# L1-distance attention: the split of 128 tiles between VectorE and ScalarE made to depend on the parity of the pair

## The chip, the core and the metric

One NeuronCore of a Trainium2 chip runs the whole program. The metric is device time in microseconds of one execution. TensorE is called PE in the rows (PEld is its weight load), VectorE DVE, ScalarE ACT, GpSimd POOL and SyncE SP. TensorE is granted one of two clocks, 1.2 or 2.4 GHz; PEclk 1.00 in a row is 2.4 GHz.

## What is computed

The program is an audio tower of five stages: a convolutional tokeniser, an attention by L1 distance, a routed feed-forward net, a causal attention, a mixture of experts. Only the second is touched. For each of 128 samples it does this (64-wide tokens, 128 tokens, 8 heads):

```python
v = (x @ wqv_w.T + wqv_b).reshape(b, t, 3 * h, d)
q, vf, vb = (v[:, :, :h], v[:, :, h:2 * h], v[:, :, 2 * h:])
k = x[:, :, None, :] * wk[None, None]
# a[b,s,t,h] = -sum_w |q[b,s,h,:] - k[b,t,h,:]| / sqrt(w)
a = _l1_scores(q, k)
a = jnp.concatenate([a, jnp.zeros((b, 1, t, h), a.dtype)], axis=1)
a = jax.nn.softmax(a, axis=1)[:, :t]
bf = jnp.einsum('bsdh,bshw->bdhw', a, vf)
bb = jnp.einsum('bdsh,bshw->bdhw', a, vb)
o = (bf + bb).sum(axis=2).reshape(b, t, d)
y = o * jax.nn.sigmoid(1.702 * o)
return x + y @ fanin_w.T + fanin_b
```

The sum over w of |q - k| for every query, key and head is nearly all of the work.

## The kernel before, in words

Two samples share the 128 partitions and are called a pair; there are 64 pairs. A pair `n` has the parity `j = n % 2`, by which its buffers (`xT`, `qs`, `nxh`) are chosen. `run` writes out pair 0 and then pairs 1 and 2, puts two pairs into one turn of a hardware loop (first an odd pair, then an even one), and writes out the last pairs again. What is called the loop's edge below lies between an even pair and the odd one after it.

For each of the 128 keys a tile of 128 x 1024 numbers (8 heads by 128 queries) is made from the queries. VectorE makes a tile as `max(q - k, 0)` (L927), ScalarE as `|q/2 - k/2|` (L967). The two differ by terms that are linear in q and k. These are added to the logits afterwards (L850) with the help of `terms`, `xterm`, `own_key` and `takes`, which say which keys VectorE made.

Four keys make a quad, so a pair has 32 quads, here q0 to q31 (`at` in the code). A quad's four tiles lie in one of `RING = 4` slots, so that both engines can be up to four quads ahead of TensorE; they wait on `used[m]` for the slot. VectorE makes the first `vector_keys(at)` tiles of a quad, ScalarE the others. Eight quads make a bank of PSUM (32 keys), so a pair has 4 banks. TensorE sums each quad's tiles over w with 8 matmuls (L997; each is two records in the trace, so a quad is 16 records).

The other work of a bank or pair is hung on fixed quads by `VECTOR_AT`, `SCALAR_AT`, `TENSOR_AT` and `BANK_AT`, and each engine goes through its list in order. The ones that matter here: VectorE does the logits of a bank (L850, 3 instructions) before its tiles of q12, q20, q28 and, for the last bank, q4 of the next pair. ScalarE's exponential (L944) follows before its tiles of q13, q21, q29 and q5; then come VectorE's sum (L857), reciprocal (L862), normalisation (L868) and transpose (L874), one quad after another. In q4 to q8 VectorE also has the terms of the new pair (L827 to L834) and two evacuations of v for the pair before (L841). TensorE makes v and the terms between q0 and q1, and the two products of attention with v (L1040, L1044; "attend" below) between q16 and q17, for the pair before.

Which quads give VectorE a third tile:

```python
THREE_AT = (1, 3)
return 3 if at % BANK_QUADS in THREE_AT else 2
```

Of the kernel before, what the change touches and what calls it, by code (L numbers as in the profile page):

```python
# [562 lines left out]
BANKS = TOK // BANK_KEYS  # L563
QUADS = 4
KEYS = 16
ROWS = 8
BANK_QUADS = BANK_KEYS // QUADS
PERIOD = TOK // QUADS
RING = 4
HP = HEADS // 4  # L570
TINY = 1e-30
FOLDS = 11
THREE_AT = (1, 3)

VECTOR_AT = dict(terms=5, v0=7, v1=9, gate=22, q=29, add=31)
SCALAR_AT = dict(gate=21)
# [1 line left out]
BANK_AT = dict(terms=12, exp=13, total=14, inverse=15, norm=16, turn=17)  # L578


def vector_keys(at):

    return 3 if at % BANK_QUADS in THREE_AT else 2


VECTOR_TILES = sum(vector_keys(at) for at in range(PERIOD))
SCALAR_TILES = TOK - VECTOR_TILES


def vector_made(at):  # L590

    return sum(vector_keys(a) for a in range(at + 1))


def scalar_made(at):

    return sum(QUADS - vector_keys(a) for a in range(at + 1))


def key_of(at, c):  # L600
# [33 lines left out]
def l1_attention(nc, A, h, PS, given, x_dram, half_dram):  # L634
# [8 lines left out]
    with ExitStack() as ctx:  # L643
        p = Part(nc, ctx, "l1")
# [5 lines left out]
        wall = p.sb("wall", [P, P])  # L650
        qsum = p.sb("qsum", [P, P])
        qsum_b = p.sb("qsum_b", [P, 1])
        own_key = p.sb("own_key", [P, QUADS, BANK_QUADS])
        xprod = p.sb("xprod", [P, BANKS, QUADS * BANK_QUADS])
        xterm = p.sb("xterm", [P, BANKS, QUADS])
        takes = p.sb("takes", [P, QUADS])
# [46 lines left out]
        with nc.Block() as block:  # L703
# [56 lines left out]
            def _(dve):  # L760
# [3 lines left out]
                for w, width in ((wk_rows, HEADS * D), (wk_cols, HEADS)):  # L764
# [21 lines left out]
                                        spread(wk_rows[:].rearrange("p (h w) -> p h w", h=HEADS), 2, 2),  # L786
                                        ALU.mult).then_inc(s.folded, 1)
                nc.vector.tensor_tensor(bq[:], bq[:], wk_cols[:], ALU.mult).then_inc(s.folded, 1)
                nc.vector.tensor_reduce(own_key[:, 0], ident[:].rearrange("p (v k) -> p k v", k=BANK_QUADS), AX.X, ALU.add)\
                    .then_inc(s.own_set, 1)  # L790
                dve.wait_ge(s.own_set, 1)
                nc.vector.tensor_reduce(takes[:, 2:3], own_key[:, 0, THREE_AT[0]:THREE_AT[1] + 1:2], AX.X, ALU.add)\
                    .then_inc(s.own_set, 1)
                dve.wait_ge(s.own_set, 2)
                nc.vector.tensor_copy(own_key[:, 1], own_key[:, 0]).then_inc(s.folded, 1)
                nc.vector.tensor_scalar(own_key[:, 2], own_key[:, 0], takes[:, 2:3], None, ALU.mult).then_inc(s.folded, 1)
                nc.vector.tensor_scalar(own_key[:, 3], own_key[:, 0], 0.0, None, ALU.mult).then_inc(s.folded, 1)
                absk = tiles[:, 0, 0, 0:HEADS]
                for b in range(2):
                    for h2 in range(HP):  # L800
# [19 lines left out]
                        PS[:, 4:6, :].rearrange("p a (h t) -> p (a h) t", t=T), spread(bq[:], 2, T), ALU.add)\  # L820
                            .then_inc(s.q, 1)

                def take_terms(n):
                    dve.wait_ge(s.terms_psum, n + 1)
                    dve.wait_ge(s.qsum, 2)
                    dve.wait_ge(s.logits, 3 * BANKS * n)
                    nc.vector.tensor_scalar(terms[:, 0], PS[:, 3, T:2 * T], qsum_b[:], None, ALU.add).then_inc(s.qterm, 1)  # L827
                    dve.wait_ge(s.qterm, n + 1)
                    nc.vector.tensor_scalar(terms[:, 1], terms[:, 0], takes[:, 2:3], None, ALU.mult).then_inc(s.terms, 1)
                    nc.vector.tensor_tensor(xprod[:], PS[:, 3, 2 * T:3 * T].rearrange("p (a k) -> p a k", a=BANKS),  # L830
                                            spread(own_key[:].rearrange("p c k -> p (c k)"), 1, BANKS), ALU.mult)\
                        .then_inc(s.xprod, 1)
                    dve.wait_ge(s.xprod, n + 1)
                    nc.vector.tensor_reduce(xterm[:].rearrange("p a c -> p (a c)"),  # L834
                                            xprod[:].rearrange("p a (c k) -> p (a c) k", k=BANK_QUADS), AX.X, ALU.add)\
                        .then_inc(s.xterm, 1)
# [54 lines left out]
                def step(at, prev, this, nxt):  # L891
                    due, bank = bank_due('terms', at, prev, this)
                    if due:
                        add_terms(due[0], bank)
                    due, bank = bank_due('total', at, prev, this)
                    if due:
                        total(due[0], bank)
                    due, bank = bank_due('inverse', at, prev, this)
                    if due:
                        inverse(due[0], bank)  # L900
                    due, bank = bank_due('norm', at, prev, this)
                    if due:
                        normalise(due[0], bank)
                    due, bank = bank_due('turn', at, prev, this)
                    if due:
                        turn(due[0], bank)
                    if nxt and at == VECTOR_AT['q']:
                        take_q(*nxt)
                    if this and at == VECTOR_AT['terms']:
                        take_terms(this[0])  # L910
                    if prev and at == VECTOR_AT['gate']:
                        gate(prev[0])
                    if prev and at == VECTOR_AT['add']:
                        add_up(prev[0])
                    if prev and at == VECTOR_AT['v0']:
                        take_v(prev[0], 0)
                    if prev and at == VECTOR_AT['v1']:
                        take_v(prev[0], 1)
                    if this:
                        n, j = this  # L920
                        m = at % RING
                        if at == 0:
                            dve.wait_ge(x_in[j], x_loads(n, j))
                        dve.wait_ge(used[m], BANK_QUADS * n + at // RING)
                        for c in range(vector_keys(at)):
                            key = key_of(at, c)
                            nc.vector.tensor_scalar(tiles[:, m, c, :], qs[:, j, :], xT[:, j, 0, key:key + 1], 0.0,  # L927
                                                    ALU.subtract, ALU.max).then_inc(s.tile_vector, 1)
# [5 lines left out]
            @block.scalar  # L934
            def _(act):
                act.wait_ge(s.zeroed, 4)
                nc.scalar.activation(warm[:], takes[:, 0:1], ACT.Exp).then_inc(s.warm, 1)

                def exponentials(n, bank):
                    g, slot = BANKS * n + bank, bank % 2  # L940
                    act.wait_ge(s.logits, 3 * (g + 1))
                    act.wait_ge(s.turned, count(g - 1))
                    act.wait_ge(s.spilled, count(16 * QUADS * (g - 1)))
                    nc.scalar.activation(a[:, slot, :, 0:T], PS[:, bank % 2, :].rearrange("p (c t) -> p c t", t=T), ACT.Exp)\  # L944
                        .then_inc(s.exp, 1)

                def gate_tanh(n):
                    act.wait_ge(s.o_psum, n + 1)
                    act.wait_ge(s.yT, n)
                    nc.scalar.activation(sig[:], PS[:, 3, 0:T], ACT.Tanh, scale=0.851).then_inc(s.sig, 1)  # L950

                def step(at, prev, this, nxt):
                    due, bank = bank_due('exp', at, prev, this)
                    if due:
                        exponentials(due[0], bank)
                    if prev and at == SCALAR_AT['gate']:
                        gate_tanh(prev[0])
                    if this:
                        n, j = this
                        m = at % RING  # L960
                        if at == 0:
                            act.wait_ge(x_in[j], x_loads(n, j))
                            act.wait_ge(s.q, n + 1)
                        act.wait_ge(used[m], BANK_QUADS * n + at // RING)
                        for c in range(vector_keys(at), QUADS):
                            key = key_of(at, c)
                            nc.scalar.activation(tiles[:, m, c, :], qs[:, j, :], ACT.Abs, scale=0.5,  # L967
                                                 bias=nxh[:, j, key:key + 1]).then_inc(s.tile_scalar, 1)

                run(act, body(step))  # L970

            @block.tensor
            def _(pe):
# [14 lines left out]
                def quad(n, at):  # L988
                    m, bank, kq = at % RING, at // BANK_QUADS, at % BANK_QUADS
                    pe.wait_ge(s.tile_vector, n * VECTOR_TILES + vector_made(at))  # L990
                    pe.wait_ge(s.tile_scalar, n * SCALAR_TILES + scalar_made(at))
# [61 lines left out]
                def step(at, prev, this, nxt):  # L1053
# [11 lines left out]
                    if nxt and at == TENSOR_AT['q']:  # L1065
                        make_q(*nxt)
                    if this:
                        quad(this[0], at)

                pe.wait_ge(x_in[0], x_loads(0, 0))  # L1070
                make_q(0, 0)
# [990 lines left out]
```

## Time and profile before

| | us |
|---|---|
| median of 3 runs | 5833.84 (5833.56 to 5840.19) |
| the profiled execution's own time | 5834.14 |
| its span, from the first instruction to the last | 5832.1 |
| first and last start of a pair's tile matmuls (L997) | 376.3 and 4556.8 |
| mean granted TensorE clock | 0.983 |

Some 4180 us, 72% of the span, are the 64 pairs of this stage. Times in rows are counted from the start of the span. In a row of the timeline, "x14" stands for 14 instructions back to back, the second number is the time from the start of the first to the end of the last, and the bracket is the engine's idle time ahead of them with what ended it.

### The profile page before, as it was taken

How to read it: one execution, taken by the hardware profiler on the slowest of the kernel's cores; microseconds unless marked ns; L12 is line 12 of the kernel's file. 1: busy time of each engine (PE TensorE's matmuls, PEld its weight loads, DVE VectorE, ACT ScalarE, POOL GpSimd, SP SyncE). 2: the span in 40 equal slices, each digit the busy share in tenths (PEclk: the TensorE clock that was granted, in tenths of full speed). 3: DMA queues.
4: the chain of work that ended last, by engine and by line, in shares of the span. 5: the costliest groups of instructions: out<-in, count | busy, mean ns of one | idle time of the engine just before them, and what ended most of it. 6: DMA issues, size and time to landing. Idle time of an engine off the chain costs nothing. (4 is left out here: it accounts for less than half of the span.)

```text
span 5832.1 us, 133464 instructions
## 1 busy us (share of the span) xinstructions
PE 5428.1 (93%) x50178; PEld 2225.8 (38%) x50198; DVE 5331.3 (91%) x8937; ACT 4971.3 (85%) x7199; POOL 161.0 (3%) x162
## 2 busy tenths in 40 slices
PE   7969999999999999999999999999999679999878
PEld 3433333333333333333333333333333456666533
DVE  5869999999999999999999999999999669999877
ACT  2559999999999999999999999999999459999844
POOL 0100000000000000000000000000000220000011
PEclk9979999999999999999999999999999889999989
DMA  8812222222222222222222222222222100000000
GB/s 142 150 37 68 75 67 66 67 76 67 68 68 67 75 65 67 66 76 67 68 68 68 75 66 66 66 75 67 67 68 74 55 1 1 0 0 0 1 12 18
DMA packets 402341, 342.67 MB, mean 59 GB/s; under 512 B 64722, under 2 KB 373970, under 8 KB 383954
## 3 DMA queue, kind: packets, MB, share of 16 engines
q1 hardware_dynamic: 401746, 334.44, 22.4%
q8 instruction: 410, 6.72, 0.5%
q14 instruction: 185, 1.52, 0.1%
HBM read 181.14 MB, written 153.11 MB: 57 GB/s over the span
## 5 line engine op out<-in xcount | busy, mean ns | idle before, releaser
L967 ACT ACTIVATE l_tiles<-l_qs,l_nxh 128x1024 f32<-128x1024 f32 x3584 | 3757.7, 1136 | 160.0 <-PE banks L997 137.5
L997 PE MATMUL banks<-l_tiles,l_window 128*32 128x512 f32 x32768 | 3622.6, 594 | 92.6 <-DVE l_tiles L927 49.5
L927 DVE TENSOR_SCALAR l_tiles<-l_qs,l_xT 128x1024 f32<-128x1024 f32 x4608 | 3165.1, 744 | 53.2 <-PE banks L997 53.1
L997 PEld LDWEIGHTS banks<-l_tiles,l_window 128*32 128x32 f32 x32768 | 1016.5, 110 | 2553.7 <-issue 2197.4
L1453 ACT ACTIVATE ca_pr<-ca_sc,ca_nmax 128x128 f32<-128x128 f32 x1024 | 397.3, 398 | 4.7 <-DVE ca_nmax L1423 4.7
L944 ACT ACTIVATE l_a<-banks 128x512 f32<-128x512 f32 x256 | 150.3, 587 | 149.3 <-DVE banks L850 149.3
L850 DVE SCALAR_TENSOR_TENSOR banks<-banks,l_xterm,l_terms 128x128 f32<-128x128 f32 x768 | 222.5, 350 | 3.2 <-PE banks L997 3.2
L868 DVE TENSOR_TENSOR l_a<-l_a,l_den 128x512 f32<-128x512 f32 x256 | 175.3, 685 | 44.7 <-issue 44.7
L1453 ACT ACTIVATION_READ_ACCUMULATOR ca_pr<-ca_sc,ca_nmax 128x1 f32 x1024 | 203.0, 198 | 0.0
L1518 PE MATMUL banks<-caw_ident,ca_pr 128*128 128x128 f32 x1024 | 139.9, 280 | 61.2 <-DVE ca_pr L1404 61.2
L874 DVE STREAM_TRANSPOSE l_aT<-l_a 128x512 f32<-128x512 f32 x256 | 180.1, 703 | 0.1
L857 DVE TENSOR_REDUCE l_den<-l_a 128x4 f32<-128x516 f32 x256 | 174.7, 682 | 0.7 <-ACT l_a L944 0.7
L1404 DVE SCALAR_TENSOR_TENSOR ca_pr<-ca_pr,caw_later,ca_tot 128x1024 f32<-128x1024 f32 x128 | 164.5, 1285 | 4.5
L1423 DVE TENSOR_REDUCE ca_nmax<-ca_sc 128x8 f32<-128x1024 f32 x128 | 156.2, 1220 | 4.4
L1420 DVE TENSOR_TENSOR ca_sc<-banks,caw_mask 128x1024 f32<-128x1024 f32 x128 | 156.0, 1218 | 3.4 <-PE banks L1510 2.6
L1566 PE MATMUL banks<-ca_prT,ca_v 128*64 128x128 f32 x2048 | 138.5, 277 | 20.8 <-ACT ca_prT L1476 20.7
L1533 PE MATMUL banks<-ca_xT,caw_wqk 64*128 64x256 f32 x1024 | 149.8, 412 | 7.1 <-DVE ca_k L1426 3.8
L841 DVE TENSOR_TENSOR l_v<-banks,l1w_bv 128x1024 f32<-128x1024 f32 x128 | 152.1, 1188 | 0.0
L1510 PEld LDWEIGHTS banks<-ca_k,ca_q 64*128 64x128 f32 x2048 | 131.3, 190 | 42.0 <-issue 41.6
L1510 PE MATMUL banks<-ca_k,ca_q 64*128 64x128 f32 x2048 | 143.9, 280 | 0.8 <-issue 0.8
L1518 PEld LDWEIGHTS banks<-caw_ident,ca_pr 128*128 128x128 f32 x1024 | 109.6, 141 | 84.3 <-DVE ca_pr L1404 80.6
L1040 PE MATMUL banks<-l_aS,l_v 128*64 128x128 f32 x2048 | 127.4, 278 | 15.1 <-DMA l_aS<-l_by_query 15.1
(268 smaller groups left out, 4256.5 us busy)
## 6 DMA issues: line engine op xcount, KB each, us to landing
l_bounce<-l_a SPq DMA_DIRECT2D x1024, 64.0 KB, 2.1
l_eT<-l_bounce SPq DMA_DIRECT2D x256, 256.0 KB, 3.2
l_by_query<-l_aT SPq DMA_DIRECT2D x1024, 64.0 KB, 2.5
l_aS<-l_by_query SPq DMA_DIRECT2D x64, 1024.0 KB, 4.8
tok_taps<-tok_bounce SPq DMA_DIRECT2D x96, 128.0 KB, 7.3
tok_xin<-in_x_rows_dram SPq DMA_DIRECT2D x64, 128.0 KB, 4.9
l_xT<-l_x SPq DMA_DIRECT2D x128, 64.0 KB, 4.0
tok_bounce<-tok_h SPq DMA_DIRECT2D x16, 257.0 KB, 3.6
```

The costliest lines, as they stand in the source:

```text
L850: nc.vector.scalar_tensor_tensor(out=logits, in0=logits, scalar=xterm[:, bank, c:c + 1], in1=terms[:, c // 2], op0=ALU.subtract, op1=ALU.add)\
L857: nc.vector.tensor_reduce(den[:, slot, :], a[:, slot, :, 0:T + 1], AX.X, ALU.add).then_inc(s.total, 1)
L868: nc.vector.tensor_tensor(e, e, spread(den[:, slot, :], 2, T), ALU.mult).then_inc(s.norm, 1)
L874: nc.vector.transpose(aT[:, slot].rearrange("p a (c k) -> p c a k", c=QUADS), a[:, slot, :, 0:T].rearrange("p c (a r) -> p c a r", r=32)). ...
L927: nc.vector.tensor_scalar(tiles[:, m, c, :], qs[:, j, :], xT[:, j, 0, key:key + 1], 0.0, ALU.subtract, ALU.max).then_inc(s.tile_vector, 1)
L967: nc.scalar.activation(tiles[:, m, c, :], qs[:, j, :], ACT.Abs, scale=0.5, bias=nxh[:, j, key:key + 1]).then_inc(s.tile_scalar, 1)
L997: mm = nc.tensor.matmul(PS[32 * c:32 * c + 32, bank % 2, :], window[:, hh, BANK_QUADS - 1 - kq:BANK_QUADS - 1 - kq + 32], tiles[:, m, :, h ...
L1404: nc.vector.scalar_tensor_tensor(out=pr[:, e], in0=pr[:, e], scalar=later[:, 0:1], in1=spread(tot[:, e], 2, TOK), op0=ALU.mult, op1=ALU.mult)\
L1423: nc.vector.tensor_reduce(nmax[:, e], sc[:, e], AX.X, ALU.max, negate=True).then_inc(s.nmax, 1)
L1453: last = nc.scalar.activation(pr[:, e, c, :], sc[:, e, c, :], ACT.Exp, bias=nmax[:, e, c:c + 1], accum_out=tot[:, e, c:c + 1])
L1510: mm = nc.tensor.matmul(PS[:, 2 + a, hp * TOK:(hp + 1) * TOK], q[rows, kslot, hp, kb % 2, kb // 2, :], k[rows, kslot, hp, kb % 2, kb // 2, ...
L1518: mm = nc.tensor.transpose(PS[:, 4 + c // 4, (c % 4) * TOK:(c % 4 + 1) * TOK], pr[:, b % 2, c, :], ident[:])
```

## The change

The tiles that VectorE makes in a bank were three in quads 1 and 3 of it and two in the other six, in every pair. Now pairs of even parity have three in quad 3 alone (68 of 128 tiles on VectorE, 60 on ScalarE), and pairs of odd parity have three in quads 3 and 5 (72 and 56, as before). The counts on which TensorE waits are worked out for a pair of pairs. `own_key` and one column of `takes` exist once for each parity, which adds five small instructions to the setup (a sum, two copies and two products).

```diff
-FOLDS = 11
-THREE_AT = (1, 3)
+FOLDS = 15
+THREE_AT = ((3,), (3, 5))
...
-def vector_keys(at):
-
-    return 3 if at % BANK_QUADS in THREE_AT else 2
...
+def vector_keys(at, j):
+
+    return 3 if at % BANK_QUADS in THREE_AT[j] else 2
...
+VECTOR_TILES = [sum(vector_keys(at, j) for at in range(PERIOD)) for j in range(2)]
...
+def vector_made(n, j, at):
+
+    return (n - j) * (sum(VECTOR_TILES) // 2) + j * VECTOR_TILES[0] + sum(vector_keys(a, j) for a in range(at + 1))
...
-        own_key = p.sb("own_key", [P, QUADS, BANK_QUADS])
+        own_key = p.sb("own_key", [P, 2, QUADS, BANK_QUADS])
...
+                for j, extra in enumerate(THREE_AT):
+                    nc.vector.tensor_reduce(takes[:, 2 + j:3 + j], own_key[:, 0, 0, extra[0]:extra[-1] + 1:2], AX.X, ALU.add)\
+                        .then_inc(s.own_set, 1)
...
-                    nc.vector.tensor_scalar(terms[:, 1], terms[:, 0], takes[:, 2:3], None, ALU.mult).then_inc(s.terms, 1)
+                    nc.vector.tensor_scalar(terms[:, 1], terms[:, 0], takes[:, 2 + j:3 + j], None, ALU.mult).then_inc(s.terms, 1)
...
-                        for c in range(vector_keys(at)):
+                        for c in range(vector_keys(at, j)):
...
-                        for c in range(vector_keys(at), QUADS):
+                        for c in range(vector_keys(at, j), QUADS):
```

Each engine's list in the loop differs only in how many tiles stand between the same other instructions. VectorE in the even pair, from the evacuation of v after q8's tiles to q15's tiles, before:

```order
L841 TENSOR_TENSOR l_v<-banks,l1w_bv 128x1024
L927 TENSOR_SCALAR l_tiles<-l_qs,l_xT 128x1024 x8
L850 SCALAR_TENSOR_TENSOR banks<-banks,l_xterm,l_terms 128x128 x3
L924 REGISTER_ALU
L927 TENSOR_SCALAR l_tiles<-l_qs,l_xT 128x1024 x4
```

The same place in the changed kernel:

```order
L846 TENSOR_TENSOR l_v<-banks,l1w_bv 128x1024
L932 TENSOR_SCALAR l_tiles<-l_qs,l_xT 128x1024 x7
L855 SCALAR_TENSOR_TENSOR banks<-banks,l_xterm,l_terms 128x128 x3
L929 REGISTER_ALU
L932 TENSOR_SCALAR l_tiles<-l_qs,l_xT 128x1024 x4
```

The tiles of q9 to q11 ahead of the logits are 7 instead of 8. In the odd pair that holds too, but the tiles of q12 and q13 behind the logits become 5 there instead of 4:

```order
L846 TENSOR_TENSOR l_v<-banks,l1w_bv 128x1024
L932 TENSOR_SCALAR l_tiles<-l_qs,l_xT 128x1024 x7
L855 SCALAR_TENSOR_TENSOR banks<-banks,l_xterm,l_terms 128x128 x3
L929 REGISTER_ALU
L932 TENSOR_SCALAR l_tiles<-l_qs,l_xT 128x1024 x5
L861 ISA
L862 TENSOR_REDUCE l_den<-l_a 128x4
```

ScalarE in the even pair, between the exponential ahead of q5 and the one ahead of q13, before (6 + 6 + 2 = 14 tiles):

```order
L944 ACTIVATE l_a<-banks 128x4x128
L967 ACTIVATE l_tiles<-l_qs,l_nxh 128x1024 x6
L964 REGISTER_ALU
L967 ACTIVATE l_tiles<-l_qs,l_nxh 128x1024 x6
L964 REGISTER_ALU
L967 ACTIVATE l_tiles<-l_qs,l_nxh 128x1024 x2
```

And now (6 + 7 + 2 = 15):

```order
L949 ACTIVATE l_a<-banks 128x4x128
L972 ACTIVATE l_tiles<-l_qs,l_nxh 128x1024 x6
L969 REGISTER_ALU
L972 ACTIVATE l_tiles<-l_qs,l_nxh 128x1024 x7
L969 REGISTER_ALU
L972 ACTIVATE l_tiles<-l_qs,l_nxh 128x1024 x2
```

One tile more stands between two exponentials in every bank of an even pair. TensorE's and SyncE's lists are the same as before.

## Rows read from the trace of the kernel before

**Rows 1.** The page: span, busy time, share and instructions of three engines.

```profile
span 5832.1 us, 133464 instructions
...
PE 5428.1 (93%) x50178; PEld 2225.8 (38%) x50198; DVE 5331.3 (91%) x8937; ACT 4971.3 (85%) x7199; POOL 161.0 (3%) x162
```

**Rows 2.** The page's costliest groups: busy us, mean ns of one, idle before.

```profile
L967 ACT ACTIVATE l_tiles<-l_qs,l_nxh 128x1024 f32<-128x1024 f32 x3584 | 3757.7, 1136 | 160.0 <-PE banks L997 137.5
...
L927 DVE TENSOR_SCALAR l_tiles<-l_qs,l_xT 128x1024 f32<-128x1024 f32 x4608 | 3165.1, 744 | 53.2 <-PE banks L997 53.1
```

**Rows 3.** Pairs 37 (odd), 38 (even): us; busy PE, PEld, DVE, ACT, POOL; PEclk; DMA.

```profile
2791.70:2856.60 64.90, 63.99 (x626) 21.79 (x630) 63.46 (x111) 59.79 (x61) 0.00 (x0) 1.00 0.26 70
2856.60:2922.80 66.20, 64.11 (x626) 21.61 (x618) 63.55 (x112) 62.18 (x63) 0.00 (x0) 1.00 0.25 67
```

**Rows 4.** Timeline of PE, pairs 37 to 39: start, us, group, idle before.

```profile
2796.12 13.94 PE L997 MATMUL banks<-l_tiles,l_window 128*32 128x512 f32 x128
2810.52 10.89 PE L997 MATMUL banks<-l_tiles,l_window 128*32 128x512 f32 x96 [0.46 <-DVE l_tiles L927]
...
2823.71 1.92 PE L997 MATMUL banks<-l_tiles,l_window 128*32 128x512 f32 x16 [0.23 <-ACT l_tiles L967]
...
2829.21 13.94 PE L997 MATMUL banks<-l_tiles,l_window 128*32 128x512 f32 x128
...
2860.97 13.94 PE L997 MATMUL banks<-l_tiles,l_window 128*32 128x512 f32 x128
...
2888.61 1.92 PE L997 MATMUL banks<-l_tiles,l_window 128*32 128x512 f32 x16 [0.23 <-ACT l_tiles L967]
...
2894.11 13.94 PE L997 MATMUL banks<-l_tiles,l_window 128*32 128x512 f32 x128
...
2909.43 12.22 PE L997 MATMUL banks<-l_tiles,l_window 128*32 128x512 f32 x112
...
2954.80 1.92 PE L997 MATMUL banks<-l_tiles,l_window 128*32 128x512 f32 x16 [0.23 <-ACT l_tiles L967]
```

**Rows 5.** Timeline of DVE in the odd pair 37.

```profile
2798.90 1.41 DVE L927 TENSOR_SCALAR l_tiles<-l_qs,l_xT 128x1024 f32<-128x1024 f32 x2
...
2808.33 5.37 DVE L927 TENSOR_SCALAR l_tiles<-l_qs,l_xT 128x1024 f32<-128x1024 f32 x8
2813.62 0.87 DVE L850 SCALAR_TENSOR_TENSOR banks<-banks,l_xterm,l_terms 128x128 f32<-128x128 f32 x3
2814.40 2.73 DVE L927 TENSOR_SCALAR l_tiles<-l_qs,l_xT 128x1024 f32<-128x1024 f32 x4
...
2817.64 1.40 DVE L927 TENSOR_SCALAR l_tiles<-l_qs,l_xT 128x1024 f32<-128x1024 f32 x2
...
2831.21 1.42 DVE L927 TENSOR_SCALAR l_tiles<-l_qs,l_xT 128x1024 f32<-128x1024 f32 x2 [0.85 <-PE banks L997]
```

**Rows 6.** Timeline of DVE in the even pair 38 and at the loop's edge.

```profile
2878.51 0.87 DVE L850 SCALAR_TENSOR_TENSOR banks<-banks,l_xterm,l_terms 128x128 f32<-128x128 f32 x3
...
2918.95 0.69 DVE L868 TENSOR_TENSOR l_a<-l_a,l_den 128x512 f32<-128x512 f32 x1 [1.58 <-issue]
```

**Rows 7.** Timeline of ACT in the even pair 38.

```profile
2861.57 0.60 ACT L944 ACTIVATE l_a<-banks 128x512 f32<-128x512 f32 x1 [0.37 <-DVE banks L850]
2862.96 14.67 ACT L967 ACTIVATE l_tiles<-l_qs,l_nxh 128x1024 f32<-128x1024 f32 x14 [0.80 <-PE banks L997]
2879.57 0.60 ACT L944 ACTIVATE l_a<-banks 128x512 f32<-128x512 f32 x1 [1.94 <-DVE banks L850]
2880.06 14.65 ACT L967 ACTIVATE l_tiles<-l_qs,l_nxh 128x1024 f32<-128x1024 f32 x14
...
2896.10 14.67 ACT L967 ACTIVATE l_tiles<-l_qs,l_nxh 128x1024 f32<-128x1024 f32 x14 [0.75 <-PE banks L997]
...
2911.42 12.59 ACT L967 ACTIVATE l_tiles<-l_qs,l_nxh 128x1024 f32<-128x1024 f32 x12 [0.17 <-PE banks L997]
```

**Rows 8.** Timeline of DVE in the stage's setup: one small instruction.

```profile
362.34 0.17 DVE L795 COPY l_own_key<-l_own_key 128x8 f32<-128x8 f32 x1
```

More of the change, by code:

```diff
@@ L578, with scalar_made @@
 BANK_AT = dict(terms=12, exp=13, total=14, inverse=15, norm=16, turn=17)
-def vector_keys(at):
-    return 3 if at % BANK_QUADS in THREE_AT else 2
[L586 to L597, printed above, removed]
+def vector_keys(at, j):
[3 more added lines that the diff above has]
+    return (n - j) * (sum(VECTOR_TILES) // 2) + j * VECTOR_TILES[0] + sum(vector_keys(a, j) for a in range(at + 1))
+def scalar_made(n, j, at):
+    return (n - j) * (TOK - sum(VECTOR_TILES) // 2) + j * (TOK - VECTOR_TILES[0]) + sum(QUADS - vector_keys(a, j)
+                                                                                       for a in range(at + 1))
 def key_of(at, c):
@@ L788, in _ @@
                 nc.vector.tensor_tensor(bq[:], bq[:], wk_cols[:], ALU.mult).then_inc(s.folded, 1)
-                nc.vector.tensor_reduce(own_key[:, 0], ident[:].rearrange("p (v k) -> p k v", k=BANK_QUADS), AX.X, ALU.add)\
+                nc.vector.tensor_reduce(own_key[:, 0, 0], ident[:].rearrange("p (v k) -> p k v", k=BANK_QUADS), AX.X, ALU.add)\
                     .then_inc(s.own_set, 1)
                 dve.wait_ge(s.own_set, 1)
[L792 to L797, printed above, removed]
+                for j, extra in enumerate(THREE_AT):
+                    nc.vector.tensor_reduce(takes[:, 2 + j:3 + j], own_key[:, 0, 0, extra[0]:extra[-1] + 1:2], AX.X, ALU.add)\
+                        .then_inc(s.own_set, 1)
+                dve.wait_ge(s.own_set, 3)
+                nc.vector.tensor_copy(own_key[:, 0, 1], own_key[:, 0, 0]).then_inc(s.folded, 1)
+                for c in range(2):
+                    nc.vector.tensor_copy(own_key[:, 1, c], own_key[:, 0, 0]).then_inc(s.folded, 1)
+                for j in range(2):
+                    nc.vector.tensor_scalar(own_key[:, j, 2], own_key[:, 0, 0], takes[:, 2 + j:3 + j], None, ALU.mult)\
+                        .then_inc(s.folded, 1)
+                    nc.vector.tensor_scalar(own_key[:, j, 3], own_key[:, 0, 0], 0.0, None, ALU.mult).then_inc(s.folded, 1)
                 absk = tiles[:, 0, 0, 0:HEADS]
@@ L821, in take_q, with take_terms @@
                             .then_inc(s.q, 1)
-                def take_terms(n):
+                def take_terms(n, j):
                     dve.wait_ge(s.terms_psum, n + 1)
@@ L828, in take_terms @@
                     dve.wait_ge(s.qterm, n + 1)
-                    nc.vector.tensor_scalar(terms[:, 1], terms[:, 0], takes[:, 2:3], None, ALU.mult).then_inc(s.terms, 1)
+                    nc.vector.tensor_scalar(terms[:, 1], terms[:, 0], takes[:, 2 + j:3 + j], None, ALU.mult).then_inc(s.terms, 1)
                     nc.vector.tensor_tensor(xprod[:], PS[:, 3, 2 * T:3 * T].rearrange("p (a k) -> p a k", a=BANKS),
-                                            spread(own_key[:].rearrange("p c k -> p (c k)"), 1, BANKS), ALU.mult)\
+                                            spread(own_key[:, j].rearrange("p c k -> p (c k)"), 1, BANKS), ALU.mult)\
                         .then_inc(s.xprod, 1)
@@ L909, in step @@
                     if this and at == VECTOR_AT['terms']:
-                        take_terms(this[0])
+                        take_terms(*this)
                     if prev and at == VECTOR_AT['gate']:
@@ L986, in _, with quad @@
                     .then_inc(s.qsum_psum, 1)
-                def quad(n, at):
+                def quad(n, j, at):
                     m, bank, kq = at % RING, at // BANK_QUADS, at % BANK_QUADS
-                    pe.wait_ge(s.tile_vector, n * VECTOR_TILES + vector_made(at))
-                    pe.wait_ge(s.tile_scalar, n * SCALAR_TILES + scalar_made(at))
+                    pe.wait_ge(s.tile_vector, vector_made(n, j, at))
+                    pe.wait_ge(s.tile_scalar, scalar_made(n, j, at))
                     if kq == 0:
@@ L1067, in step @@
                     if this:
-                        quad(this[0], at)
+                        quad(*this, at)
                 pe.wait_ge(x_in[0], x_loads(0, 0))
```

## The prediction

> **What bounds the kernel now.** I read the page first for the three compute engines. TensorE, VectorE and ScalarE are busy 93, 91 and 85% of the span [rows 1], so no share names a bound. Then I took the busy time of two pairs in the middle of the stage [rows 3]. In the odd pair's 64.90 us TensorE is busy 63.99, VectorE 63.46, ScalarE 59.79; in the even pair's 66.20 us they are busy 64.11, 63.55 and 62.18. VectorE idles 2 to 4% of them, and ScalarE 5.1 and 4.0 us.
>
> Which of them sets the end is read from the timeline of TensorE. A quad without a wait takes 1.72 us: eight take 13.94 us and seven 12.22 [rows 4]. In pair 37 q1 starts at 2796.12 and q16 at 2823.71, which is 27.59 us for 15 quads that need 15 x 1.72 = 25.80. So 1.79 us are lost. In pair 38 it is 2888.61 - 2860.97 = 27.64, and 1.84 us are lost [rows 4]. The first loss is ended by a VectorE tile (q9, at 2810.52), the last by a ScalarE tile (q16). From q17 on eight quads follow back to back in either pair. So each pair loses its time between q8 and q16, and nowhere else except at the loop's edge.
>
> Why there is read from the other two timelines. The ring is full again after attend: VectorE waits 0.85 us for the slot of q21, until 2831.21, 2.00 us after q17 began at 2829.21 [rows 4, 5]. From then until q20 of the next pair it does not wait for TensorE, and the evacuations of v fall into this stretch. It reaches the logits of the first bank late, at 2878.51 in pair 38 [rows 6]. ScalarE has waited 1.94 us for them when its exponential starts at 2879.57, and then makes the eight tiles of q13 to q16 in one row from 2880.06 [rows 7]. Fourteen tiles take 14.65 us and one alone 1.14 [rows 2, 7], so one follows the other after (14.65 - 1.14)/13 = 1.04 us. The eighth ends at 2880.06 + 7 x 1.04 + 1.14 = 2888.48, and q16 starts at 2888.61. The chain that bounds a pair is therefore: slot of q21, VectorE's list up to the logits before q12, exponential, eight ScalarE tiles, q16, attend, q17. It takes 64.90 us into the even pair (2823.71 to 2888.61) and 66.19 into the odd one (to 2954.80), where the loop's edge lies within it: VectorE has 1.58 us of "issue" there [rows 4, 6].
>
> **The change, part by part.** A VectorE tile costs (2813.62 - 2808.33)/8 = 0.66 us in a row of tiles [rows 5].
>
> *Into the even pair.* Between q21 of an odd pair and the logits before q12 of the even one, VectorE gains a third tile in q21 and q29 and loses one in q25, q1 and q9. That is one tile less, 0.66 us. At q1 to q8 it stands against TensorE where it stood before, so no new wait for a slot arises. Logits and exponential come 0.66 us earlier if ScalarE is free: it now makes 15 tiles after 2862.96, the last ends at 2862.96 + 14 x 1.04 + 1.14 = 2878.66, and the exponential would be due at 2879.57 - 0.66 = 2878.91 [rows 7]. It is free by a quarter of a microsecond. The eight tiles of q13 to q16 are the same eight, so q16 comes at 2887.95: **0.66 us** gained.
>
> *ScalarE in the rest of the even pair.* It has 15 tiles in place of 14 in each bank, 1.04 us more each. At q21 it waited 0.75 us for the slot, at q29 0.17, before q5 0.37 and 0.80 [rows 7]; these waits go first. At q29 it is about 1.1 us later against TensorE than before. The tiles of q31 end at 2911.42 + 5 x 1.04 + 1.14 = 2917.76 and TensorE takes them at 2909.43 + 6 x 1.72 = 2919.75 [rows 4, 7], so 2.0 us of lead become about 0.9. I cost it at nothing; the cover is this lead, and if it is gone every 0.1 us late costs 0.1 us a pair of pairs, 3 us in all. What would be late next is q31 and with it the odd pair's q0, behind which v, terms and that pair's logits are queued.
>
> *Into the odd pair.* From q21 of the even pair to the logits, VectorE loses tiles at q25, q1 and q9 and gains one at q5: before q5 it could be 1.32 us early. But q5 needs the slot of q1, which began at 2796.12 and is free 2.00 us later at 2798.12, where q5's tiles now start at 2798.90 [rows 4, 5]. It can be early by 0.78 only. The third tile of q5 costs 0.66 and the missing one of q9 gives it back, so q12 is 0.78 us early. Its tiles ended at 2814.40 + 0.66 + 0.75 = 2815.81 and end at 2815.03. TensorE gets them 0.13 us later, the step seen at q16 above, at 2815.16, and without waits it would be at q12 at 2796.12 + 11 x 1.72 = 2815.04. So the loss up to q12 shrinks to 0.12. Behind the logits VectorE now has three tiles for q13 and ScalarE one. The last of VectorE's ends at 2814.40 + 3 x 0.66 + 0.75 - 0.78 + 0.66 = 2817.01, and q13 starts at 2817.14. q14: 2817.64 + 1.40 - 0.12 + 0.13 = 2819.05 [rows 5]. From there TensorE runs at its own 1.72: q16 at 2822.49 instead of 2823.71, **1.22 us** gained. ScalarE has one tile less in q13 and is ahead of that.
>
> *Weighing a tile's price.* The Trainium skill ("ScalarE: Activation LUTs", Rules for kernel authors) budgets about 0.3 us per ACTIVATE and 0.83 ns an element, an estimate of 1.15 us for 1024. The row agrees as a duration (1.136 us mean [rows 2]), but not as a spacing (1.04). By 1.15 each, the even pair's 60 tiles alone would take 69 us and the change would cost time; by the row they take 62.4.
>
> *Setup.* Five more small VectorE instructions, at most 0.17 us each as the copy of the same shape [rows 8]: between 0 and 0.9 us; I take 0.4. The counts on which TensorE waits are still one register instruction each, as its list is unchanged.
>
> **Sum.** 31 odd and 31 even pairs are in this state: 31 x (1.22 + 0.66) = 58.3 us. The first pairs have not yet built up the loss, and the gap at the edge varies; I take 2 us off for that, and 0.4 for the setup: 56 us. The profiled execution took 5834.1 us, the median of the runs is 0.3 us less, so I forecast **5778 us**. The bounds: a slip of 0.25 us in either pair moves the sum by 8 us, and the two together by 16. The wait that decides at the even pair's exponential has just that margin. The likeliest case's own range is 5762 to 5795.
>
> **The rivals.**
>
> *The even pair gains nothing.* ScalarE's quarter of a microsecond at the exponential is used up, or its later tiles of q29 to q31 push TensorE back by the 0.66 us. For it: the margins of 0.25 and 0.9 us are small. Against: both are worked out from spacings that repeat to 0.01 us. Then 31 x 1.22 = 38 us come, less 2.4: 5798.
>
> *The stall goes altogether.* If VectorE's lead lasts in both pairs, 31 x (1.79 + 1.84) = 112 us come back: 5722. Against it: the eight ScalarE tiles need 2.08 us a quad and TensorE 1.72, so the even pair can't lose its stall while they start with the exponential.
>
> *ScalarE becomes the bound; slower.* The work goes from the engine with 0.66 us a tile to the one with 1.04. The place is the even pair. ScalarE's busy time there, 62.18 us [rows 3], gets four tiles at 3757.7/3584 = 1.05 [rows 2], 66.4 us. That is more than the 66.20 us that the pair takes now. It also waited 0.37 + 0.80 + 1.94 + 0.75 + 0.17 = 4.03 us in it [rows 7]. If these waits stayed, the even pair would take 70.4 us and 31 x (4.2 - 1.2) = 93 us would be lost: 5927. It decides against the change from the point at which 1.9 us of the stall's gains are eaten. For it: the busy sum. Against: busy time counts the overlap of neighbours (1.14 against 1.04), by spacing the list takes 64.6 us; and waits for a slot or for logits shrink when the waiting engine comes later. The Trainium skill has a rule on this side ("ScalarE: Activation LUTs", Rules for kernel authors: max, add and the like on VectorE, not ScalarE), and one on the other ("Perfetto Trace Analysis", Optimizing Scalar/DVE Operations: when DVE is saturated, handing some work to Scalar may make sense). The rows show VectorE at 96 to 98% and lean to the second.
>
> *Nothing changes.* TensorE would be the true bound and the gaps at q9 to q16 an artefact of modelled ends. For it: its busy time of 64 us a pair. Against: the starts, not the ends, lie 27.6 us apart instead of 25.8. 5834.
>
> **How the numbers follow.** Chances: the forecast 0.62; only the odd pair gains 0.19; the whole stall 0.05; nothing 0.06; slower 0.08. Faster is the sum of the first three, 0.86. About 0.2% (12 us) is what a measurement of this kernel can tell from no change. The range takes in the first two cases with their slips, 5755 to 5805, and leaves out 0.19.
>
> **What would show it.** The starts of q16 should lie 64.2 us apart into an even pair and 65.0 into an odd one. In the even pair ScalarE's wait for the logits before q13 falls from 1.94 to about 0.3 us and q13 to q16 still take 2.1 us each; VectorE's wait at q21 grows to about 1.5. In the odd pair q9 starts without a wait, and q16 is released by no ScalarE tile. VectorE's tiles number 4480 and ScalarE's 3712. Wrong would be: TensorE waiting for ScalarE in q29 to q31 or q0, an exponential that waits for its own engine, or VectorE losing its lead at q13 by more than 0.7 us.

## The result and the profile after

The changed kernel takes 5778.06 us (median of 4 runs, 5773.85 to 5781.84), the kernel before 5834.5 (5833.56 to 5840.19). The ratio is 0.9901, 95% interval 0.9884 to 0.9918. The forecast was 5778, in a range of 5755 to 5805. The profiled execution took 5776.87 us, 57.3 less than the one of before. That the total came out exact is partly luck: below, several terms that the sum left out or mis-sized are found, and they cancel.

The page of the changed kernel, with the lines that answer to [rows 1, 2] and to the exponential:

```profile
span 5775.1 us, 133469 instructions
...
PE 5407.0 (94%) x50178; PEld 2233.0 (39%) x50198; DVE 5254.0 (91%) x8814; ACT 5091.8 (88%) x7327; POOL 161.4 (3%) x162
...
L972 ACT ACTIVATE l_tiles<-l_qs,l_nxh 128x1024 f32<-128x1024 f32 x3712 | 3897.3, 1138 | 112.8 <-PE banks L1002 90.0
...
L932 DVE TENSOR_SCALAR l_tiles<-l_qs,l_xT 128x1024 f32<-128x1024 f32 x4480 | 3085.1, 745 | 79.3 <-PE banks L1002 78.6
...
L949 ACT ACTIVATE l_a<-banks 128x512 f32<-128x512 f32 x256 | 148.6, 580 | 17.9 <-DVE banks L855 17.9
```

128 tiles have gone from VectorE (4608 to 4480) to ScalarE (3584 to 3712). VectorE's wait for slots has grown from 53.2 us to 79.3 [rows 2], and ScalarE's exponentials wait 17.9 us in all for logits. Before, they waited 149.3 us:

```profile
L944 ACT ACTIVATE l_a<-banks 128x512 f32<-128x512 f32 x256 | 150.3, 587 | 149.3 <-DVE banks L850 149.3
```

Busy time of the same two pairs, 37 and 38 (columns as in [rows 3]):

```profile
2760.30:2824.00 63.70, 63.61 (x626) 21.96 (x630) 63.01 (x110) 61.05 (x63) 0.00 (x0) 1.00 0.27 71
2824.00:2889.30 65.30, 63.70 (x630) 21.71 (x625) 61.75 (x108) 64.69 (x67) 0.00 (x0) 1.00 0.25 69
```

ScalarE is now busy for 64.69 of the even pair's 65.30 us. There ScalarE, not VectorE, has the least room left.

TensorE's timeline in pair 37, in pair 38 and at the loop's edge, to be held against [rows 4]:

```profile
2764.73 28.30 PE L1002 MATMUL banks<-l_tiles,l_window 128*32 128x512 f32 x256
2792.97 1.97 PE L1045 MATMUL banks<-l_aS,l_v 128*64 128x128 f32 x32
...
2828.37 24.32 PE L1002 MATMUL banks<-l_tiles,l_window 128*32 128x512 f32 x224
2852.84 1.92 PE L1002 MATMUL banks<-l_tiles,l_window 128*32 128x512 f32 x16 [0.16 <-ACT l_tiles L972]
2855.00 1.92 PE L1002 MATMUL banks<-l_tiles,l_window 128*32 128x512 f32 x16 [0.23 <-ACT l_tiles L972]
...
2889.26 1.92 PE L1002 MATMUL banks<-l_tiles,l_window 128*32 128x512 f32 x16 [1.21 <-ACT l_tiles L972]
```

In the odd pair the gap ahead of q9 and the two ScalarE gaps ahead of q15 and q16 are gone, as forecast: q1 to q16 are one row of 16 quads. Attend starts at 2792.97; q16 begins 1.86 us ahead of attend (2825.57 and 2823.71 in the timeline of before), so q1 to q16 take 26.4 us instead of 27.6, of which 25.8 are needed (15 x 1.72). In the even pair only the gap ahead of q9 is gone. q15 and q16 still wait for ScalarE's tiles, and q1 to q16 take 2855.00 - 2828.37 = 26.63.

The last row is q0 of pair 39, at the loop's edge, and it names a ScalarE tile. TensorE's weight load, which comes first, waits there for nothing that the profile shows:

```profile
2889.25 0.16 PEld L1002 LDWEIGHTS banks<-l_tiles,l_window 128*32 128x32 f32 x8 [2.12 <-issue]
```

ScalarE's tiles of that quad are the seventh and eighth after 2878.77, so the last ended at 2878.77 + 7 x 1.04 + 1.14 = 2887.19, 2.1 us before q0. The edge is therefore TensorE's own.

ScalarE in the even pair, to be held against [rows 7]:

```profile
2829.18 0.57 ACT L949 ACTIVATE l_a<-banks 128x512 f32<-128x512 f32 x1
2830.36 15.71 ACT L972 ACTIVATE l_tiles<-l_qs,l_nxh 128x1024 f32<-128x1024 f32 x15 [0.61 <-PE banks L1002]
2845.98 0.57 ACT L949 ACTIVATE l_a<-banks 128x512 f32<-128x512 f32 x1
2846.45 15.69 ACT L972 ACTIVATE l_tiles<-l_qs,l_nxh 128x1024 f32<-128x1024 f32 x15
```

Fifteen tiles in 15.71 us are (15.71 - 1.14)/14 = 1.04 us each, as worked out. The wait of 1.94 us ahead of the second exponential is gone altogether (forecast 0.3). The exponential starts at 2845.98, in line behind fifteen tiles that end at 2830.36 + 15.71 = 2846.07, so it now waits for its own engine, which the prediction had named as a sign of being wrong. What it costs is small: VectorE's logits are done at 2844.87 + 0.88 = 2845.75, and before, the exponential began 0.19 us behind them, so it would have been due at 2845.94 and comes at 2845.98. ScalarE has no idle time from 2830.36 to the exponential ahead of the next pair's q5.

VectorE: the logits ahead of q12 in the even pair, the wait for q21's slot, and the edge after it:

```profile
2844.87 0.88 DVE L855 SCALAR_TENSOR_TENSOR banks<-banks,l_xterm,l_terms 128x128 f32<-128x128 f32 x3
...
2862.49 1.42 DVE L932 TENSOR_SCALAR l_tiles<-l_qs,l_xT 128x1024 f32<-128x1024 f32 x2 [1.52 <-PE banks L1002]
...
2872.79 2.08 DVE L932 TENSOR_SCALAR l_tiles<-l_qs,l_xT 128x1024 f32<-128x1024 f32 x3 [0.20 <-PE banks L1002]
...
2884.99 0.69 DVE L873 TENSOR_TENSOR l_a<-l_a,l_den 128x512 f32<-128x512 f32 x1 [1.60 <-issue]
```

The wait at q21 is 1.52 (forecast about 1.5).

### The profile page after: what moved, and what is told of

The parts are those of the page before. It is cut to its first block and busy times, and to the rows that moved or that the text cites. A ratio compares the mean times of both kernels' runs of the same rounds, so it can differ in the third digit from the quotient of the medians.

```text
span 5775.1 us, 133469 instructions
## 1 busy us (share of the span) xinstructions
PE 5407.0 (94%) x50178; PEld 2233.0 (39%) x50198; DVE 5254.0 (91%) x8814; ACT 5091.8 (88%) x7327; POOL 161.4 (3%) x162
## 3 DMA queue, kind: packets, MB, share of 16 engines
q14 instruction: 185, 1.52, 0.1%
## 5 line engine op out<-in xcount | busy, mean ns | idle before, releaser
L972 ACT ACTIVATE l_tiles<-l_qs,l_nxh 128x1024 f32<-128x1024 f32 x3712 | 3897.3, 1138 | 112.8 <-PE banks L1002 90.0
L932 DVE TENSOR_SCALAR l_tiles<-l_qs,l_xT 128x1024 f32<-128x1024 f32 x4480 | 3085.1, 745 | 79.3 <-PE banks L1002 78.6
L949 ACT ACTIVATE l_a<-banks 128x512 f32<-128x512 f32 x256 | 148.6, 580 | 17.9 <-DVE banks L855 17.9
```

## The measure used below

The start of q16 is taken from the trace for pairs 6 to 59, and its mean distance to the q16 before is given for even and for odd pairs. The distance is split at q1 of the later pair. A change in the first part is TensorE's own, at the loop's edge; a change in the second is the stall. The last column is the distance from q0 of pair 0 to q0 of pair 1. Some kernels have "fills": small VectorE instructions added to the setup, each clearing one column of a spare tile, only to move the loop along in VectorE's stream. "Place" is where VectorE's loop then begins, in instructions after its place in the kernel before; the change itself moves it by -3 (five more in the setup, eight tiles less in pairs 0 and 2).

| kernel | place | into even (to q1 + from q1) | into odd (to q1 + from q1) | pair 0, us |
|---|---|---|---|---|
| before | 0 | 64.89 (37.25 + 27.64) | 66.15 (38.70 + 27.45) | 59.67 |
| changed | -3 | 63.86 (37.23 + 26.63) | 65.12 (38.72 + 26.40) | 63.95 |
| setup only | +5 | 64.52 (37.25 + 27.27) | 67.91 (38.85 + 29.06) | 60.81 |
| odd pairs only | +5 | 65.17 (37.23 + 27.93) | 66.84 (38.84 + 28.00) | 60.91 |
| even pairs only | -3 | 63.88 (37.25 + 26.63) | 65.82 (38.82 + 27.01) | 63.84 |
| changed, 3 fills | 0 | 64.21 (37.23 + 26.97) | 65.37 (38.97 + 26.40) | 63.87 |
| before, 5 fills | +5 | 64.52 (37.25 + 27.27) | 67.83 (38.80 + 29.03) | 59.69 |
| before, 13 fills | +13 | 64.52 (37.25 + 27.26) | 65.87 (39.05 + 26.82) | 60.29 |
| before, 61 fills | +61 | 64.52 (37.25 + 27.26) | 65.94 (39.12 + 26.82) | 60.08 |
| 68 tiles in all pairs | -3 | 64.47 (37.25 + 27.22) | 65.56 (38.87 + 26.69) | 63.84 |
| pair 0 with 72 | +13 | 63.86 (37.23 + 26.63) | 65.36 (38.96 + 26.40) | 59.67 |
| swapped | +13 | 63.66 (37.25 + 26.40) | 65.67 (39.04 + 26.63) | 59.71 |
| even pairs' third in quad 5 | -3 | 63.50 (37.23 + 26.27) | 65.24 (38.57 + 26.67) | 63.83 |
| quad 5 and pair 0 with 72 | +13 | 63.50 (37.23 + 26.27) | 65.19 (38.78 + 26.40) | 60.28 |

The changed kernel gains 1.03 us into each even pair and 1.03 into each odd one, where 0.66 and 1.22 were forecast. The traces also differ in a VectorE wait that no edit was meant to touch: in odd pairs the addition to `h` waits 0.53 us behind `z` before (first fence) and 0.16 after (second).

```profile
2851.22 0.29 DVE L888 TENSOR_TENSOR h<-h,l_z 128x128 f32 x1 [0.53 <-DVE l_z L884]
```

```profile
2818.92 0.29 DVE L893 TENSOR_TENSOR h<-h,l_z 128x128 f32 x1 [0.16 <-DVE l_z L889]
```

This addition lies between q21 of the odd pair and q12 of the even one, and the 0.37 between the two waits is what the way into the even pair gained beyond the forecast. My theory A was that the placement of the tiles makes all of the gain; theory B was that the place of VectorE's instructions in its stream makes a part.

## First set: the change taken apart, and its instructions moved

**Setup only.** Only the code around the split is new; the split is the old one.

```diff
-THREE_AT = ((3,), (3, 5))
+THREE_AT = ((1, 3), (1, 3))
```

> The changed kernel's code with the tiles of before (a third VectorE tile in quads 1 and 3 of a bank, in every pair), so that only the five small setup instructions and the wording of the counts differ from before. Theory A, the placement of tiles does it all: 5834 us plus 0.4, q16 64.9 us apart into even and 66.15 into odd pairs. Theory B, part of the gain comes from the instructions' place in VectorE's stream (the wait of the addition to h behind z in odd pairs, 0.53 us before and 0.16 in the changed kernel, 31 x 0.37 = 11 us): if the five instructions shift that away too, about 5823 us, with q16 64.5 us apart into even pairs.

Measured: 5876.91 us, ratio 1.0067 (1.005 to 1.0084). Both theories missed: 40 us are lost. Into even pairs the 0.37 us are gained, as B has it; into odd ones 1.76 us are lost, which neither had. The timeline of VectorE at the loop's edge of this kernel shows where:

```profile
2811.23 0.69 DVE L873 TENSOR_TENSOR l_a<-l_a,l_den 128x512 f32<-128x512 f32 x1 [1.48 <-issue]
2813.52 1.42 DVE L932 TENSOR_SCALAR l_tiles<-l_qs,l_xT 128x1024 f32<-128x1024 f32 x2 [1.60 <-issue]
```

The first row is the wait that before and the changed kernel have too. The second is new: one instruction of the engine further on, VectorE stands still again, and no other engine releases it.

**Odd pairs only.**

```diff
-THREE_AT = ((3,), (3, 5))
+THREE_AT = ((1, 3), (3, 5))
```

> Only the odd pairs changed: third tiles in quads 3 and 5 there, 1 and 3 in even pairs, 72 tiles on VectorE in either. By the chain: into an odd pair VectorE loses the tile of q1 and q9 and gains q5's, 0.66 us early, minus what q13 and q14 give back, about 1.1 us gained; into an even pair it has one tile more (q21, q29 against q25), 0.66 us lost. 31 x 0.44 = 14 us gained, 5820 us. Rival, only the total of tiles on an engine counts: no change, 5834.

Measured: 5864.24 us, ratio 1.0042 (1.0028 to 1.0057). Against before the forecast is wrong, as this kernel has the second wait of the edge too. Against the setup-only run, whose loop begins at the same place, it holds: 67.91 - 66.84 = 1.07 gained into odd pairs (forecast 1.1), 65.17 - 64.52 = 0.65 lost into even ones (0.66).

**Even pairs only.**

```diff
-THREE_AT = ((3,), (3, 5))
+THREE_AT = ((3,), (1, 3))
```

> Only the even pairs changed: a third tile in quad 3 alone there, quads 1 and 3 in odd pairs; 68 and 72 tiles. By the chain: into an even pair two tiles less ahead of the logits (q1, q9), 1.32 us, but ScalarE's 15 tiles end only 0.9 us before the old exponential, so 0.9 gained; into an odd pair one less (q25), 0.66. 31 x 1.56 = 48 us, less 4.3 in pair 0, where ScalarE's 60 tiles outlast TensorE: 5790 us. Rival, the odd pairs' shift of tiles is what gains: 5834 or slower.

Measured: 5798.26 us, ratio 0.993 (0.9913 to 0.9946), 8 us above the forecast: into odd pairs 0.33 us come (66.15 - 65.82), not 0.66. VectorE has one tile less ahead of the even pair's logits than in the changed kernel, and the distance into even pairs is the same, 63.88 against 63.86. The even pair's exponential ahead of q13 waits for nothing there. So ScalarE's 15 tiles are the limit at that place.

**The changed kernel, 3 fills.** The loop's instructions are put where they stood before.

```diff
+                for c in range(3):
+                    nc.vector.memset(pad[:, c:c + 1], 0.0)
                 step = 0
```

> The changed kernel with three small VectorE fills added in the setup, so that VectorE's instructions in the loop's odd pair stand at the same count from the start of the program as in the kernel before (five more in the setup, eight tiles less in pairs 0 and 2). Theory B: the wait of the addition to h in odd pairs is 0.53 us again and the time 5777 + 11 = 5788 us. Theory A: 0.16 us stays, 5777.5 us.

Measured: 5793.77 us, ratio 0.992 (0.9903 to 0.9937). The addition to `h` in an odd pair:

```profile
2829.87 0.26 DVE L892 SCALAR_TENSOR_TENSOR l_z<-banks,l1w_fan_b 128x128 f32<-128x128 f32 x1
2830.66 0.29 DVE L896 TENSOR_TENSOR h<-h,l_z 128x128 f32 x1 [0.53 <-DVE l_z L892]
```

Theory B holds: the wait is back, and the distance into even pairs is 64.21 where the forecast of the sum, made at this place, was 64.89 - 0.66 = 64.23. ScalarE's exponential is the forecast one too: it waits 0.24 us for the logits, where about 0.3 was forecast.

```profile
2857.67 0.60 ACT L952 ACTIVATE l_a<-banks 128x512 f32<-128x512 f32 x1 [0.24 <-DVE banks L858]
```

The time is 6 us above this run's forecast, as TensorE's edge takes 38.97 us here instead of 38.72.

This run and the kernel before have the same place, so the difference between them is the split alone: 43 us by the medians (5836.74 for the kernel before beside it). The interval overlaps that of the changed kernel; the distances tell the two apart. Into even pairs it is 0.68 us and into odd ones 0.78 (66.15 - 65.37), of which the stall gives 1.05 and the edge takes back 0.27.

## Second set: the kernel before, moved; and ScalarE's limit

**Before, 5, 13 and 61 fills.** The kernel before with so many fills in the setup, as above, and nothing else.

> The kernel before with five small VectorE fills (one column of a spare tile each) in the setup and nothing else, so that the loop's instructions stand five further in VectorE's stream. If the place in the stream is what cost the setup-only run its 40 us, this takes the same: a second wait of about 1.6 us without a releaser behind the first instruction of the loop's body, 31 times, less what TensorE's own edge hides, the addition to h at 0.16 us in odd pairs, 5875 us. If the new code of the setup and its counts cost the 40 us, this takes 5835.

Measured: 5873.05 us, ratio 1.0065 (1.0048 to 1.0082). The distances are those of the setup-only run to 0.1 us. The new setup code costs nothing that these runs can tell; the place does. At the edge:

```profile
2811.43 0.69 DVE L871 TENSOR_TENSOR l_a<-l_a,l_den 128x512 f32<-128x512 f32 x1 [1.71 <-issue]
2813.66 1.41 DVE L930 TENSOR_SCALAR l_tiles<-l_qs,l_xT 128x1024 f32<-128x1024 f32 x2 [1.53 <-issue]
```

> The kernel before with 13 such fills. The changed kernel's loop starts 3 instructions nearer to the start of VectorE's stream than before's. If places repeat every 16 instructions, 13 further is the same place as 3 nearer: no second wait at the edge, 0.16 us at the addition to h in odd pairs, 5834 - 11 + 1 = 5824 us. If they repeat at a longer distance, something else, most likely 5834.

> The kernel before with 61 such fills: the same place as 3 nearer if places repeat every 16, 32 or 64 instructions. Then no second wait at the edge, 0.16 us at the addition to h in odd pairs, 5834 - 11 + 4 for the fills = 5827 us. This would be the time of the tiles of before at the place of the changed kernel, so the change of tiles itself is worth the rest, some 49 us.

Measured: 5816.45 us, ratio 0.9967 (0.9954 to 0.9979), and 5818.47 us, ratio 0.9971 (0.9961 to 0.9981). The addition waits 0.16 us in both, as forecast, but these are not the changed kernel's place: VectorE has no wait at the edge at all. The group of the normalisation on the page, where that wait had its 44.7 us in 29 edges, before (first fence) and with 13 fills (second):

```profile
L868 DVE TENSOR_TENSOR l_a<-l_a,l_den 128x512 f32<-128x512 f32 x256 | 175.3, 685 | 44.7 <-issue 44.7
```

```profile
L871 DVE TENSOR_TENSOR l_a<-l_a,l_den 128x512 f32<-128x512 f32 x256 | 174.8, 683 | 0.0
```

So places do not repeat every 16 instructions, since 3 nearer and 13 further differ, nor every 64, since 61 further differs too. Moving the old kernel by 13 small instructions gives 0.33%, where the change gave 0.99%. Little of the 1.5 us at the edge is returned, as TensorE's own edge then rises from 38.70 to 39.05 and VectorE waits for the terms and for q5's slot instead.

Three states of VectorE at the edge are seen: one wait (loop start moved by -3 or 0), two (+5), none (+13, +61). What the waits are can be read from the DMA queues on the page. Queue 14 carries instructions, before (first fence) and with 13 fills (second):

```profile
q14 instruction: 185, 1.52, 0.1%
```

```profile
q14 instruction: 40, 0.33, 0.0%
```

The difference is 145 packets, 5 for each of the loop's 29 jumps back. The nine kernels that wait at the edge have 185 or 186 packets, the five that don't 40 or 41. In all nine, one of them starts 0.98 to 1.41 us after each of VectorE's jumps, and at least 2.76 us pass from the jump until VectorE takes up the next instruction, while it finishes two tiles that it was given before. In the five, no packet follows the jump and the next instruction comes after 0.32 us. Only VectorE's list was moved, so this is the fetch of VectorE's own instructions, and it is what VectorE waits for at the edge.

The Trainium skill ("Runtime: NRT & Kernel Launch", Instruction fetch mechanics) says that an engine other than TensorE holds two blocks of 256 instructions, fetched in order, and that a taken jump whose target is in neither waits for a fetch. In the trace one turn of the loop is 280 entries of VectorE (276 in the changed kernel). If a block ends a few instructions behind the place where the body begins at +5, the rule gives all three states: up to 0 the jump's target lies in a block already dropped; at +5 so few instructions are left in that block that VectorE waits for the next one too; from +13 on the body lies in two blocks and the jump finds its target. The fetches in the traces agree with it. Where the blocks end was not measured, and the packets here are of 8192 bytes (1.52 MB in 185) where that section's blocks are of 16 KiB.

The 0.37 us at the addition, present at place 0 alone, stays open. A packet of the same queue starts 0.7 us after the addition there, 1.1 to 1.4 us after it at -3 and over 3 us before it at +5, and none is near it at +13 and +61; so a fetch may be behind this wait as well, but no run tests it.

**68 tiles in all pairs**, and 4 fills.

```diff
-THREE_AT = ((3,), (3, 5))
+THREE_AT = ((3,), (3,))
```

> The changed kernel with odd pairs given the even pairs' split too (a third VectorE tile in quad 3 of a bank alone, 68 tiles in every pair), and four fills so that the loop starts where it does in the changed kernel. ScalarE has 60 tiles in every pair, 64.6 us by spacing. An odd pair took 63.66 us, so ScalarE now sets it: q16 about 64.7 us apart into each pair, or 65.1 where the edge lies, 31 x 1.0 = 31 us more than the changed kernel and about 4 more in pair 63's end: 5810 us. Rival, the stall goes as VectorE has more time: 5770 or faster.

Measured: 5810.25 us, ratio 0.9959 (0.9945 to 0.9973), the time as forecast, though it falls otherwise on the pairs (64.47 and 65.56, where 64.7 and 65.1 were forecast). Two pairs take 64.47 + 65.56 = 130.03 us against 63.86 + 65.12 = 128.98. In the even pair three quads now wait for ScalarE ahead of attend instead of two:

```profile
2872.72 1.93 PE L1005 MATMUL banks<-l_tiles,l_window 128*32 128x512 f32 x16 [0.15 <-ACT l_tiles L975]
2874.80 1.92 PE L1005 MATMUL banks<-l_tiles,l_window 128*32 128x512 f32 x16 [0.15 <-ACT l_tiles L975]
2876.96 1.92 PE L1005 MATMUL banks<-l_tiles,l_window 128*32 128x512 f32 x16 [0.23 <-ACT l_tiles L975]
```

So "ScalarE becomes the bound" is real one step further on: 60 tiles in one pair of two can be carried, in both they can't.

## Third set: looking for a better split

**Pair 0 with 72**, and 12 fills.

```diff
+def kind(n, j):
+
+    return 1 if isinstance(n, int) and n == 0 else j
...
-                        for c in range(vector_keys(at, j)):
+                        for c in range(vector_keys(at, kind(n, j))):
```

> The changed kernel with pair 0 alone given the split of odd pairs (72 tiles on VectorE), and 12 fills, so that the loop starts at 13 after the place of before, which is 3 nearer plus 16. Pair 0 took 59.67 us before and 63.95 in the changed kernel, as it has neither v nor attend and ScalarE's 60 tiles outlast TensorE there. Expected: about 60 us in pair 0, 4 us off the whole, 5773 us. Rival: pair 0's time is made good by pair 1 to 4, no difference, 5777.

Measured: 5782.96 us, ratio 0.9917 (0.9901 to 0.9934), 10 us above the forecast. Pair 0 does fall from 63.95 to 59.67 us. But the edge of TensorE takes 38.96 instead of 38.72, 31 times, 7 us, and the sum is no gain. This kernel and the one before with 13 fills have the same place, and there the split is worth less: 0.9917 against 0.9967, or 0.5%, and that with pair 0 spared; it is 0.66 us into even pairs (64.52 - 63.86) and 0.51 into odd ones (65.87 - 65.36).

**Swapped**, and 12 fills.

```diff
-THREE_AT = ((3,), (3, 5))
+THREE_AT = ((3, 5), (3,))
```

> The changed kernel with the two splits swapped: 72 tiles on VectorE in even pairs (quads 3 and 5), 68 in odd ones (quad 3), the loop's start at 13. An odd pair has no edge of the loop in it and took 63.66 us from q0 to q0, less than the 64.6 us of ScalarE's list with 60 tiles; the even pair has some 1.4 us of edge more. So ScalarE sets the odd pairs, about 1.0 us more each: 5808 us. Rival, only the mean of the two splits counts: 5777.

Measured: 5787.46 us, ratio 0.9929 (0.9912 to 0.9945), a miss by 20 us. The stalls only change places (26.40 into even, 26.63 into odd pairs) and no pair is held to 64.6 us. I had compared ScalarE's list with one pair's time, but it needs to keep up only over two: in this trace ScalarE works without an idle stretch from q5 of an odd pair (2767.51) to q12 of the even one (2846.73), and what it is late by is made good in the even pair.

**Even pairs' third tile in quad 5**, alone and with the edit of pair 0.

```diff
-THREE_AT = ((3,), (3, 5))
+THREE_AT = ((5,), (3, 5))
```

> The changed kernel with the even pairs' third tile in quad 5 of a bank instead of quad 3 (THREE_AT = ((5,), (3, 5))), so that ScalarE has seven tiles and not eight in q13 to q16 behind the exponential. q16 would come 1.04 us earlier by that chain; VectorE's three tiles at q13 then hold q16 to some 0.5 us before its place now, and ScalarE's list of 64.6 us leaves about 0.5 us in the even pair's 65.18. Expected: 0.45 us off each even pair, 14 us, 5763 us. Rival: the even pair's stall is VectorE's and stays, or grows with three tiles behind the logits, 5777 or slower.

> Both of the two last edits: the even pairs' third tile in quad 5 of a bank, pair 0 with the split of odd pairs, 12 fills. If they add up, 4 us less than the run with quad 5 alone: 5759 us.

Measured: 5770.36 us, ratio 0.9895 (0.9878 to 0.9911), and 5771.6 us, ratio 0.9898 (0.9881 to 0.9914). The forecasts were 5763 and 5759. Into even pairs 0.36 us are gained (forecast 0.45), as ScalarE then has seven tiles instead of eight behind the exponential; in the first, 0.12 are lost into odd ones. The two edits do not add up: with both, TensorE's edge takes 38.78 us instead of 38.57. Both medians lie some 7 us under the changed kernel's 5778, but the kernel before ran 5 us faster beside them than beside the changed kernel (5829.68 and 5834.5), and the intervals of the ratios overlap. A version better than the changed kernel is not shown.

## Why the prediction was right, and where it was not

**The bound.** Right. The stall between q8 and q16 was VectorE's list up to the logits and the eight ScalarE tiles behind the exponential. One VectorE tile more or less in that list moved q16 by 0.65 us (odd pairs only) and 0.68 (3 fills).

**Into the even pair, 0.66.** Right for the tiles, as the same place shows twice: 0.68 with 3 fills and 0.66 at +13. The measured 1.03 holds 0.37 more, from VectorE's addition to `h`. Here the prediction took the rest of VectorE's list to run as before, which failed: waits that no other engine releases changed with the place in the stream. 31 x 0.37 = 11 us more than forecast.

**Into the odd pair, 1.22.** Mis-sized: 1.03, and 0.78 at the old place, where the edge of TensorE takes 0.27 of it. I took the 27.59 us of one pair for the stall, where the mean from q1 to q16 is 27.45; in the kernel before the stall is shorter after a late edge of TensorE. The working itself was close: 26.40 left, and 2822.49 - 2796.12 = 26.37 forecast. 31 x 0.19 = 6 us less.

**ScalarE hidden in the even pair.** Right at the old place (0.24 us of wait left at the exponential), but in the changed kernel the 0.37 us at the addition use that up, and a sign of being wrong appears, the exponential that waits for its own engine. Anything more is lost: the even-pairs-only run gives VectorE 0.66 us more there and gains nothing (63.88 against 63.86). The lead in q29 to q31 was enough: no gap is seen there, and the ScalarE tile that the row names at q0 was done 2.1 us earlier.

**The first pairs, 2 us.** Wrong in kind: the 2 us were taken off for a loss not yet built up, but pair 0 was slowed from 59.67 to 63.95 us, since it has no v and no attend, and ScalarE's 60 tiles (62.4 us) outlast TensorE. That term was missing.

**Sum.** 31 x (1.03 + 1.03) = 63.9 gained; 4.3 lost in pair 0, 0.6 in the setup (first tile matmul 376.9 instead of 376.3) and 1.8 behind the stage (5832.1 - 4555.5 = 1276.6 us from q31's start in pair 63 to the end, 5775.1 - 4496.7 = 1278.4 now): 57.2, and the spans differ by 57.0. Against the forecast of 56 that is 11.5 us more at the addition, and less by 5.9 into odd pairs, 2.3 in the first pairs (4.3, and 2 were taken off), 1.8 behind the stage and 0.2 in the setup. The 11.5 us are luck: they come from where the five setup instructions and the fewer tiles happen to move the loop. At the old place the same split takes 5794 us, 16 more than forecast. And had the loop begun 5 instructions further instead of 3 nearer, about 1.7 us an edge, 50 us, would have hidden most of the gain. This last is worked out from the moved kernel before; the changed kernel itself wasn't run at that place.

## What to carry to other kernels

Follow the chain of one period from the point at which every engine waits for the same slot, and price an edit by what it adds to that chain, not by an engine's share. Before crediting a gain under 1% to an edit in a hardware loop, run the old kernel with a few small instructions ahead of the loop as well: here that alone gave between +0.65 and -0.33%, and the split by itself gave 0.8 or 0.5%, by the place, where the comparison of the two kernels as written said 0.99. A pair outside the steady state, such as the first, needs a term of its own.

## What the hardware showed that was not expected

- VectorE stood still 1.5 us, twice some 1.6 us or not at all after the jump back of the loop, by the number of instructions ahead of the loop alone. Where it waited, queue 14 had 185 packets of instructions or one more, where it did not, 40 or 41.
- By the same number, it stood still 0.16 or 0.53 us at one addition.
- TensorE's way from q16 of an even pair to q1 of the odd one took between 38.57 and 39.12 us in these kernels, though its own list is the same in all of them. Up to 31 x 0.5 = 16 us hang on it. In the five kernels where VectorE does not wait at the edge it was 38.78 to 39.12, in the others 38.57 to 38.97, so VectorE's wait there does not decide it alone. Its cause is open.
